# Forward columns transposed by VectorE out of PSUM, forward rows with constants as weights

**Profiler page.** How to read it: one execution, slowest core, us unless ns; L and a number is a source line. 1 busy time by engine, 2 the same in 40 slices (tenths; PEclk the granted TensorE clock), 3 DMA queues, 4 the chain that set the end, 5 groups by cost and what they waited for, 6 DMA issues and landing times.

```text
span 1368.1 us, 86482 instructions
## 1 busy us (share of the span) xinstructions
PE 1214.1 (89%) x39118; PEld 765.8 (56%) x39118; DVE 821.3 (60%) x1386; ACT 762.5 (56%) x1424; POOL 192.1 (14%) x227
## 2 busy tenths in 40 slices
PE   3789999997799999987999999979999999496896
PEld 2646666565566665655656656555665665254453
DVE  5646666665366666663666666636666666346398
ACT  3356666664466666654666666636666666114243
POOL 0001111110010111100001111000010004940000
PEclk9999999999799999997999999979999999897798
DMA  5002000000002000000030000000450000000000
GB/s 208 2 3 102 36 0 0 0 0 3 3 14 124 0 0 0 0 2 4 0 138 0 0 0 0 0 5 1 57 66 0 0 0 6 6 1 1 0 9 23
DMA packets 41875, 27.90 MB, mean 20 GB/s; under 512 B 39896, under 2 KB 41048, under 8 KB 41304
## 3 DMA queue, kind: packets, MB, share of 16 engines
q1 hardware_dynamic: 41816, 26.99, 6.8%
HBM read 25.93 MB, written 1.05 MB: 20 GB/s over the span
## 4 chain that ended last, share of the span: by engine, by line
PE 74%; issue 8%; ACT 7%; POOL 4%; DVE 4%; DVEq 0%; POOLq 0%; ACTq 0%
PE ps L441 11%; PE ps L453 11%; PE ps L428 10%; PE ps L464 9%; PE ps L495 9%; PE ps L485 8%; ACT V L722 6%; PE ps L508 4%; PE ps L526 3%; PE ps L668 2%; PE ps L662 2%; PE ps L687 2%; POOL G L1229 1%; POOL fws L1224 1%; POOL G L1227 1%
## 5 line engine op out<-in xcount | busy, mean ns | idle before, releaser
L728 ACT ACTIVATE R<-ps 128x512 f32<-128x512 f32 x512 | 269.9, 618 | 141.3 <-PE ps L453 141.3
L918 DVE STREAM_TRANSPOSE RT<-R 128x1024 f32<-128x1024 f32 x256 | 317.3, 1241 | 0.4
L1180 POOL COPY Zs<-Z 128x288 f32 (+1 forms) x128 | 94.9, 741 | 897.7 <-PE ps L428 844.6
L932 DVE TENSOR_TENSOR G<-G,ps 128x256 f32 (+1 forms) x128 | 53.9, 421 | 245.5 <-PE ps L495 245.5
L453 PE MATMUL ps<-V,cs 24*64 24x512 f32 x2048 | 146.1, 623 | 37.2 <-ACT V L722 37.2
L733 ACT COPY US<-ps 128x512 f32<-128x512 f32 x256 | 137.6, 589 | 72.8 <-PE ps L464 72.8
L722 ACT COPY V<-ps 128x512 f32<-128x512 f32 x256 | 137.4, 589 | 63.7 <-PE ps L441 63.7
L428 PE MATMUL ps<-w1c,Zs 64*32 64x64 f32 x12288 | 154.3, 228 | 9.8 <-POOL Zs L1180 7.3
L441 PE MATMUL ps<-cs,Zt 64*64 64x64 f32 x8192 | 155.6, 226 | 6.2 <-DVE Zt L912 3.5
L441 PEld LDWEIGHTS ps<-cs,Zt 64*64 64x64 f32 x8192 | 137.3, 139 | 41.1 <-issue 41.1
L938 DVE TENSOR_TENSOR H<-H,ps 128x144 f32 (+1 forms) x256 | 109.0, 476 | 73.3 <-PE ps L508 73.3
(11 more groups left out here) (180 smaller groups left out, 1036.3 us busy)
## 6 DMA issues: line engine op xcount, KB each, us to landing
fws<-in_fw SPq DMA_DIRECT2D x4, 4608.0 KB, 13.7
fws<-in_x SPq DMA_DIRECT2D x64, 64.0 KB
out<-fws SPq DMA_DIRECT2D x16, 64.0 KB, 2.1
cs<-in_const SPq DMA_DIRECT2D x1, 825.5 KB, 7.2
sm<-in_small SPq DMA_DIRECT2D x1, 435.0 KB, 4.9
fws<-in_ew SPq DMA_DIRECT2D x12, 16.0 KB, 2.0
R<-in_ew SPq DMA_DIRECT2D x1, 192.0 KB, 3.7
pbd<-in_pT SPq DMA_DIRECT2D x4, 0.4 KB
```

The costliest lines, as they stand in the source:

```text
L728: act.activation(r_part(g), ps[:, g, :].rearrange("p (w a x) -> p w a x", w=4, x=2), ACT.Relu).then_inc(r_ready, 1)
L918: ve.transpose(RT[:, i].rearrange("p a b c d -> p (a b c d)"), R[:, i].rearrange("p a b c -> p (a b c)")).then_inc(rt_ready, 1)
```

**Starting point.**

| | before |
|---|---|
| time, median of 3 runs (lowest to highest) | 1371.15 us (1369.39 to 1372.15) |
| time of the profiled execution | 1369.91 us |
| its span | 1368.1 us |
| TensorE matmul busy | 1214.1 us, 89% |
| TensorE weight loads busy | 765.8 us, 56% |
| VectorE busy | 821.3 us, 60% |
| ScalarE busy | 762.5 us, 56% |
| GpSimd busy | 192.1 us, 14% |
| mean granted TensorE clock | 0.954 |

**Computes.**

```python
def fourier_layer(x, fw_i):                      # 32 channels, 64 x 64
    x_ft = jnp.fft.rfft2(x, s=(M, N), norm='ortho')
    lo = jnp.einsum('bixy,ioxy->boxy', x_ft[:, :, :M1, :M2], w_lo)    # M1 = M2 = 12
    hi = jnp.einsum('bixy,ioxy->boxy', x_ft[:, :, -M1:, :M2], w_hi)
    ...
    return jnp.fft.irfft2(out_ft, s=(M, N), norm='ortho')

for i in range(L):                               # L = 4
    x1 = fourier_layer(h, fw[i])
    x1 = jax.nn.relu(conv1x1(x1, w1_w[i], w1_b[i]))
    x1 = conv1x1(x1, w2_w[i], w2_b[i])
    h = h + x1
h = conv1x1(jax.nn.relu(conv1x1(h, q1_w, q1_b)), q2_w, q2_b)
h = _layernorm(h + _L0_attn_ref(h, ...))
h = _layernorm(h + _L0_ffn_ref(h, ...))
```

**Change tried.** The inverse-column matmul takes a 25th row, in which the bias b1 now stands (it was added by VectorE before). R and the order of channels are laid out in another way. The forward columns go to banks 4 and 5, and VectorE transposes them in 32x32 blocks straight from PSUM into UT. The forward rows take the cosines and sines as weights and UT as the moving operand, in 32 matmuls of 96 columns into banks 2 to 5; ScalarE copies their result to XS, three TensorE transposes turn it (turn_x), and ScalarE copies it to XT. The loops of all three engines are put in a new order, and modes_w2 and add_h run one pair later.

```diff
+        f["col_inv"][32 * g + 24] = 8.0
...
-    r = np.zeros((2, S, 2, 2, NKX))
-    r[:, :, 0, 0], r[:, :, 0, 1] = np.cos(tx).T / 8, -np.sin(tx).T / 8
-    r[:, :, 1, 0], r[:, :, 1, 1] = np.sin(tx).T / 8, np.cos(tx).T / 8
-    f["row_fwd"][:] = r.reshape(128, 96)
+    r = np.zeros((2, 2, S, 2, 32))
+    r[0, 0, :, 0, :NKX], r[0, 1, :, 1, :NKX] = np.cos(tx).T / 8, np.cos(tx).T / 8
+    r[0, 0, :, 1, :NKX], r[0, 1, :, 0, :NKX] = -np.sin(tx).T / 8, np.sin(tx).T / 8
+    r = r[0].reshape(2, 2, 32, 64).transpose(2, 0, 1, 3)
+    f["row_fwd"][:] = np.tile(r.reshape(32, 256), (4, 1))
...
-        bz = sb("bz", L, K6, C, 2)
...
-        R = sb("R", 2, 32, 16, 2)
-        RT = sb("RT", 2, 2, 4, 2, 64)
-        US = sb("US", 2, 512)
-        U = sb("U", 2 * NKY, C)
+        R = sb("R", 2, 32, 8, 4)
+        RT = sb("RT", 2, 2, 4, 4, 32)
+        UT = sb("UT", 2, 4, 2, 2, 32)
+        XS = sb("XS", 3 * 128)
...
         def r_part(g):
 
-            return R[:].rearrange("p i g w x -> p w (i g) x")[:, 4 * g:4 * g + 4]
+            return R[:, g // 2].rearrange("p a w x -> p w a x")[:, 4 * (g % 2):4 * (g % 2) + 4]
...
             def cols_inv(n, first=False):
                 pe.wait_ge(v_ready, 2 * n + 2)
                 if not first:
-                    pe.wait_ge(h_add, n)
+                    pe.wait_ge(h_add, n - 1)
+                    pe.wait_ge(x_ready, n - 1)
                 own_wait()
                 vv = V[:].rearrange("p i (j w x) -> p j w i x", j=2, w=4)
                 for g in range(4):
                     for j in range(2):
-                        a = mm(ps[64 * j:64 * j + 64, g, :], K("col_inv")[32 * g:32 * g + 24, :], vv[32 * g:32 * g + 24, j], start=True, stop=True)
+                        a = mm(ps[64 * j:64 * j + 64, g, :], K("col_inv")[32 * g:32 * g + 25, :], vv[32 * g:32 * g + 25, j], start=True, stop=True)
                 a.then_inc(pe_b, 1)
 
-            def cols_fwd(n, first=False):
+            def cols_fwd(n):
                 pe.wait_ge(r_ready, 4 * n + 4)
-                if not first:
-                    pe.wait_ge(x_ready, n)
                 own_wait()
                 for g in range(4):
                     for j in range(2):
                         r = slice(64 * j, 64 * j + 64)
-                        a = mm(ps[32 * g:32 * g + 32, 6 + j, :], K("col_fwd")[r, :], r_part(g)[r], start=True, stop=True)
+                        a = mm(ps[32 * g:32 * g + 32, 4 + j, :], K("col_fwd")[r, :], r_part(g)[r], start=True, stop=True)
                 a.then_inc(pe_c, 1)
 
-            def turn_us(n):
-                pe.wait_ge(us_ready, 2 * n + 2)
+            def rows_fwd(n, last=False):
+                pe.wait_ge(ut_ready, 2 * n + 2)
+                if last:
+                    pe.wait_ge(x_ready, n)
+                else:
+                    pe.wait_ge(r_ready, 4 * n + 6)
                 own_wait()
-                for j in range(2):
-                    for w in range(4):
-                        a = pe.transpose(ps[:, 6 + j, 128 * w:128 * w + 128], US[:, j, 128 * w:128 * w + 128], K("ident"))
-                    a.then_inc(pe_t, 1)
-
-            def rows_fwd(n):
-                pe.wait_ge(u_act, n + 1)
-                pe.wait_ge(u_dve, n + 1)
+                uv = UT[:].rearrange("p j w i h (k r m) -> p (j w) i h r k m", k=4, r=2)
+                for i in range(2):
+                    q = slice(64 * i, 64 * i + 64)
+                    for ri in range(2):
+                        for h in range(2):
+                            c = 64 * (2 * ri + h)
+                            for g in range(4):
+                                r = slice(32 * g, 32 * g + 32)
+                                a = mm(ps[q, 2 + g, 0:96].rearrange("p (w k m) -> p w k m", w=8, k=3), K("row_fwd")[r, c:c + 64],
+                                       uv[r, :, i, h, ri, 0:3, :], start=(ri == 0 and h == 0), stop=(ri == 1 and h == 1))
+                a.then_inc(pe_d, 1)
+
+            def turn_x(n):
+                pe.wait_ge(xs_ready, n + 1)
                 own_wait()
-                for kg in range(3):
-                    for ri in range(2):
-                        for b in range(2):
-                            r = slice(64 * b, 64 * b + 64)
-                            for h in range(2):
-                                m = 8 * kg + 4 * ri + 2 * h
-                                a = mm(ps[64 * h:64 * h + 64, 6 + b, 48 * kg:48 * kg + 48], U[r, m:m + 2, :].rearrange("p a c -> p (a c)"),
-                                       K("row_fwd")[r, 48 * ri:48 * ri + 48], start=(ri == 0), stop=(ri == 1))
-                a.then_inc(pe_d, 1)
+                for k in range(3):
+                    a = pe.transpose(ps[:, 2, 128 * k:128 * k + 128], XS[:, 128 * k:128 * k + 128], K("ident"))
+                a.then_inc(pe_t, 1)
 
             def grow(n):
                 pe.wait_ge(rt_ready, 2 * n + 2)
...
                 own_wait()
                 for v in range(2):
                     for xt in range(4):
-                        a = mm(ps[32 * xt:32 * xt + 32, 5, 0:256], qs[:, v].rearrange("p a b -> p (a b)"),
-                               RT[:, :, :, xt, v, :], start=(v == 0), stop=(v == 1))
+                        a = mm(ps[32 * xt:32 * xt + 32, 7, 0:256], qs[:, v].rearrange("p a b -> p (a b)"),
+                               RT[:, v, :, :, xt, :].rearrange("p i a y -> p (i a) y"), start=(v == 0), stop=(v == 1))
                 a.then_inc(pe_g, 1)
 
-            def modes_w2(n):
+            def modes_w2(n, last=False):
                 pe.wait_ge(x_ready, n + 1)
                 pe.wait_ge(h_add, n + 1)
+                if not last:
+                    pe.wait_ge(r_ready, 4 * n + 12)
                 own_wait()
-                xv = XT[:].rearrange("p (i k r x) -> p k i r x", i=2, k=3, r=2)
+                xv = XT[:].rearrange("p (k i r x) -> p k i r x", i=2, k=3, r=2)
                 for blk in range(4):
                     r = slice(32 * blk, 32 * blk + 32)
                     for ri in range(2):
                         o = 32 * (2 * (blk // 2) + ri)
-                        a = mm(ps[o:o + 32, 2 * (blk % 2), 0:144].rearrange("p (k i x) -> p k i x", k=3, i=2), w2r[r, :], xv[r, :, :, ri, :], start=True, stop=True)
+                        a = mm(ps[o:o + 32, blk % 2, 0:144].rearrange("p (k i x) -> p k i x", k=3, i=2), w2r[r, :], xv[r, :, :, ri, :], start=True, stop=True)
                 a.then_inc(pe_w2, 1)
...
-                modes_w1(l * BP, first=True)
-                rows_inv(l * BP)
-                cols_inv(l * BP, first=True)
-                modes_w1(l * BP + 1, first=True)
-                cols_fwd(l * BP, first=True)
-                rows_inv(l * BP + 1)
-                turn_us(l * BP)
-                cols_inv(l * BP + 1)
-                with pe.Fori(0, BP - 2) as t:
+                n = l * BP
+                modes_w1(n, first=True)
+                rows_inv(n)
+                cols_inv(n, first=True)
+                modes_w1(n + 1, first=True)
+                rows_inv(n + 1)
+                cols_fwd(n)
+                cols_inv(n + 1, first=True)
+                grow(n)
+                rows_fwd(n)
+                modes_w1(n + 2)
+                turn_x(n)
+                rows_inv(n + 2)
+                cols_fwd(n + 1)
+                cols_inv(n + 2)
+                with pe.Fori(1, BP - 2) as t:
                     n = l * BP + t
                     grow(n)
                     rows_fwd(n)
                     modes_w1(n + 2)
+                    modes_w2(n - 1)
+                    turn_x(n)
+                    rows_inv(n + 2)
                     cols_fwd(n + 1)
-                    modes_w2(n)
-                    rows_inv(n + 2)
-                    turn_us(n + 1)
                     cols_inv(n + 2)
                 n = l * BP + (BP - 2)
                 grow(n)
                 rows_fwd(n)
+                modes_w2(n - 1)
+                turn_x(n)
                 cols_fwd(n + 1)
-                modes_w2(n)
-                turn_us(n + 1)
                 n = l * BP + (BP - 1)
                 grow(n)
-                rows_fwd(n)
-                modes_w2(n)
+                rows_fwd(n, last=True)
+                modes_w2(n - 1, last=True)
+                turn_x(n)
+                modes_w2(n, last=True)
...
             def relu(n):
                 act.wait_ge(pe_b, n + 1)
                 act.wait_ge(rt_ready, 2 * n)
-                for g in range(4):
-                    act.activation(r_part(g), ps[:, g, :].rearrange("p (w a x) -> p w a x", w=4, x=2), ACT.Relu).then_inc(r_ready, 1)
-
-            def us_copy(n):
-                act.wait_ge(pe_c, n + 1)
-                for j in range(2):
-                    cp(US[:, j, :], ps[:, 6 + j, :]).then_inc(us_ready, 1)
-
-            def u_a(n):
-                act.wait_ge(pe_t, 2 * n + 1)
-                dst, src = u_part(0)
-                cp(dst, src).then_inc(u_act, 1)
```

(149 more changed lines are left out.)

**Effect.** Change in run time: +5.2%.

| | before | after |
|---|---|---|
| time, median | 1370.27 us (1367.33 to 1372.15, 4 runs) | 1441.51 us (1438.19 to 1445.32, 4 runs) |
| profiled execution, its span | 1369.91 us, 1368.1 us | 1438.19 us, 1436.4 us |

The ratio is 1.0516 with a 95% interval of 1.0494 to 1.0538: the change costs 71 us.

What follows compares the result with a forecast made beforehand. TensorE was taken to bound the loop: 7.84 us a pair, less 1.02, plus 0.41 for transposes, 0.43 wait and half a microsecond for forward rows, gives 8.2; about 45 us over some 122 pairs. Forecast 1414 us, range 1345 to 1435.

Steps and rivals of the forecast that it cites:

- TensorE sets the pace: Steady loop: TensorE bounds each batch pair, 7.84 us with almost no gap; other engines' work counts only where TensorE waits.
- the place of the removed transposes: Between inverse rows and inverse columns: forward columns move in, it stays about 1.35 us long, gaining 1.02 us per pair.
- The wait was forecast at 0.43 us: Before the forward rows: they wait for the first two Relus, starting about 1.43 us after the growth instead of 1.00.
- half a microsecond more: Forward rows: 16 passes in a row on each of four tiles take 1.4 to 1.5 us, against 0.92 before.
- The rival: Forward rows: second half's tiles start beside the first's; rows near 0.8 us, pair near 7.6, kernel about 1348 us; faster 0.34.
- Layer ends exchange one chain of copies for another of like length: At the layer ends: one chain of copies replaces another of like length; no time was added for it.
- the forecast rate: Loop pairs: 0.37 us more for each of some 122 pairs, about 45 us in all.

**Why the prediction was wrong.**

The prediction named the right direction and the right mechanism in the loop, but put the size at 45 us where 71 us were measured; 1414 us with a range up to 1435 us, against 1441.5 us. (45 us on top of the 1371 us before would be 1416.) It left out what happens at the start of a layer.

**The main cause.** The forward rows now write PSUM banks that the Relus of the next pair still read, so TensorE stands idle for 0.41 us a pair, until two of four Relus are done, on the path that sets the end. With the rows of the two free banks done first and the wait put between the halves, the kernel took 1388.3 us; with that same order and the wait put back in front, 1444.3 us. The wait is worth 56 us, against a loss of 71 us. The Trainium skill, "TensorEngine Tiling (Array Packing)", section "Gotcha 1: PSUM Pressure", says that different row tiles write to different PSUM banks and cannot access one bank at once; the new rows do run as four row tiles into four banks, and no run here put two row tiles of the forward rows into one bank.

**What was forecast rightly.** TensorE sets the pace: without the wait a pair falls from 8.44 us to 7.87 us and nothing takes the time over. Moving the forward columns into the place of the removed transposes gains their slot of 1.02 us; that place stayed at 1.35 us, as forecast. The wait was forecast at 0.43 us; 0.41 us of idle time and a start 0.48 us later were measured. (The rows that the forecast goes by, a Relu start 0.25 us behind the growth and half of 2.11 us, give 1.31 us; the rest of its 1.43 us has no source there.) The forward rows were forecast to need half a microsecond more, since their loop uses half of the array at a time; they need 0.54 us more in one layer and 0.39 us in the three others. There the rows were put too high, and that by luck hid a part of what the sum left out.

**Where a reason was only half right.** The forecast put the rows at 1.4 to 1.5 us with four tiles in turn, and at 0.8 us with all eight running. With the loops reordered so that all eight take turns they came down to 1.07 us in the second layer and 0.97 us in the others, and the kernel to 1415.9 us. So the order costs 0.31 and 0.26 us where it was put at some 0.6. The rest may go with the count of 64 passes and their weight loads, where there were 48 before; no run changed that count. The rival, by which all tiles run at once and the kernel ends at 1348 us, is out: even with the tiles in turn it was 3% slower than before. (With 0.8 us of rows the forecast's own sum gives a pair of 7.54 us, and so less than 1348 us.) The Trainium skill, "TensorE: Matmul & The Clock Gate", section "Part 3: Packing small matmuls — row/col tiling", says that matmuls start and end strictly in program order; the run in which the order of the loops alone took the rows from 1.38 to 1.07 us fits this, and no run tests it by itself.

**The step that failed.** "Layer ends exchange one chain of copies for another of like length" put everything outside the regular pairs at nothing, and left out the start of a layer. The change writes one more pair out ahead of the loop, and TensorE pauses there with no releaser: once in each layer before (1.17, 1.01, 0.64 and 0.59 us), twice after (1.35 and 1.90, 1.29 and 1.52, 0.56 and 1.15, 0.87 and 1.71 us). These pauses are 6.9 us longer together. Behind the second one the granted clock fell to 0.50, the lower of its two levels, for 3.41 us in three of the four layers, where before it was 1.00 in the same pairs; work at half the clock for that long loses at most 1.7 us each time, some 5 us by this estimate. The first two intervals of the layers became 14.8 us longer, and 12 to 20 us longer than before in the three other runs with the loop written this way. The last intervals, which were to stay alike, became 4.1 us shorter.

The second omission is in the loop: 0.12 us a pair, since the weight loads of modes_w2 begin only when modes_w1 has ended, where the loads of the group there before began ahead of that end; and 0.07 us, since three transposes hold 0.48 us and not three eighths of 1.09. In the pairs that adds up to 0.45 us in three layers and 0.60 us in one, where 0.37 was forecast: 53.7 us over the 112 regular intervals, where that rate gives 41. So the loop accounts for some 12 us of the miss, and so do the layer starts: 14.8 us, less the 3 us that the forecast rate gives their eight pairs.

What pauses TensorE at the start of a layer stays open: the gaps stand under "issue", where the profile shows no cause, and no run changed the length of the code alone. Some rows speak for the loading of program code. The two gaps of a layer stand exactly 512 TensorE instructions apart in the trace, in all four layers after; the loop's later passes show none above 0.5 us; and the queue that carries instructions moved 1.03 MB after and 0.87 MB before. The Trainium skill, "Runtime: NRT & Kernel Launch", section "Instruction fetch mechanics", says that an engine's code is refilled in blocks of 256 instructions, and that the cost of crossing into the next block is mostly hidden. The distance of 512 agrees with such blocks; gaps of 0.56 to 1.90 us, if they are these crossings, are not hidden.

Why the change brought nothing even without the wait: a pair then takes 7.87 us against 7.84 before. The 1.02 us gained by the forward columns pay for three new transposes (0.48), longer forward rows (0.45) and the 0.12 us at modes_w2. The 16 us by which that kernel still stood above the one before lie for the most part outside the loop's regular pairs, which make up 3 us. The copies and transposes that moved from ScalarE to VectorE (38.9 us less, 40.2 us more busy) were not on the path before, and moving them bought nothing.

**What to carry to other kernels.**

When a step is moved to other PSUM banks, ask who still reads those banks at that moment, and put the part that needs no freed bank first, so that the wait falls behind work: here one wait was 56 of 71 us. When matmuls on small tiles are rewritten, go round all tiles of the array in turn: here the same 64 passes held 1.07 us over eight tiles and 1.38 us over four (0.97 and 1.23 us in other layers). A pair written out ahead of a loop isn't free: here one more in each layer went with one more pause of TensorE, and often with a lower clock behind it.

**What the runs showed of the hardware.**

The same 64 passes of forward rows held 1.23 us in three layers and 1.38 us in the second, in the changed kernel at a granted clock of 1.00 in the stretch of the second layer from 500 to 600 us; what makes the difference is open. In three layers TensorE's granted clock fell to 0.50 for 3.41 us behind gaps of 1.90, 1.52 and 1.71 us in the first two pairs; the transposes of the forward rows' result took 0.90 us in such a stretch and 0.55 us at a clock of 1.00. With eight tiles in turn it stayed at 1.00 behind a gap of 1.95 us in the second layer, so the length of a gap alone doesn't decide it. Four tiles in turn took about the same time with two row groups and both output halves (1.35 us in the second layer) as with four row groups and one half (1.38 us). VectorE's 32x32-block transposes took 695 ns for 128x512 out of PSUM, against 1235 ns for 128x1024 in SBUF, a little more than half. ScalarE's copy of the forward rows' result, 128x384, took 836 ns on average, against 509 ns for its copy of 128x384 to Zt; it was hidden, since TensorE didn't wait for it in the loop.
